# Two attention layers with feed-forwards: the order of transposes, statistics and weight splitting around the middle feed-forward

### What does this kernel compute?

```python
x = x + L0_xattn(layernorm(x), ctx)   # causal self and cross attention, then @ Wp + bp
x = x + L0_ffn(layernorm(x))          # probs = softmax(xf @ Wr.T); h = gelu(xf @ W1 + b1)
                                      # (h @ W2 + b2) * probs[:, eid], eid = 7
x = x + L1_xattn(layernorm(x), ctx, ctx)   # queries, 16 heads of 32, then @ Wo + bo
x = x + L1_ffn(layernorm(x), rhs)     # both sides quantised to int8, product, scales
```

### What was edited?

The `t` transposes of the next turn move between the third and the last `w` group; those of the first turn run ahead of the turns. The `u` transposes are made two before the ninth and two before the tenth hidden group, the queries before the eleventh. VectorE takes the layer norm's statistics of each tile right after the tile is written, not four in a row in front of the norm; the helper `layer_norm` is parted in two. GpSimd's squares follow the tenth hidden group, where they followed the eighth. In the second attention the number of weight pieces that may have been split is limited to the index of the attention chunk.

```diff
@@ -173,7 +173,17 @@
     for t in range(TT):
-        dve.bn_stats(s.stats[:, t, :], x[:, t, :]).then_inc(s.ln_seq, 1)
+        statistics(dve, s, x, t)
+    normalise(dve, s, x, xn, ready, std_done)
+
+
+def statistics(dve, s, x, t):
+    dve.bn_stats(s.stats[:, t, :], x[:, t, :]).then_inc(s.ln_seq, 1)
+
+
+def normalise(dve, s, x, xn, ready, std_done):
+
+
     wait_alone(dve, s.dve_passed, s.ln_seq, ready + TT)
     for t in range(TT):
         dve.bn_aggr(s.mv[:, t, :], s.stats[:, t, :]).then_inc(s.ln_seq, 1)
@@ -1067,7 +1077,7 @@
                     if steps[t][5] == "late":
                         pool.wait_ge(pv_done, t + 1)
                         pool.dma_start(out=exps(t), in_=exps(t - 1), accum_op=ALU.add).then_inc(paired[pair_of[t]], 16)
-                        if product and pieces < product.PIECES:
+                        if product and pieces < min(product.PIECES, steps[t][1]):
                             product.split_piece(pool, const["ident"][:], pieces)
                             pieces += 1
@@ -1218,13 +1228,14 @@
         count = {"y": TT, "t": CT, "r": 1, "f": FT, "w": TT, "u": CT, "q": CT}
-        order = [(k, j) for k in "trfyw" for j in range(count[k])]
+        order = [(k, j) for k in "rfyw" for j in range(count[k])]
+        order[-1:-1] = [("t", j) for j in range(CT)]
         done = {k: s.sem(f"{k}_done") for k in count}
         free = {k: s.sem(f"{k}_read") for k in count}
         hi = {k: s.sem(f"{k}_hi") for k in "tuq"}
         CREDIT = {"u": CT, "q": CT}
-        of_turn = lambda k, i: i + 1 if k == "y" else i - 1 if k in "uq" else i
+        of_turn = lambda k, i: i + 1 if k in "yt" else i - 1 if k in "uq" else i
         nth = lambda k, i, j: CREDIT.get(k, 0) + of_turn(k, i) * count[k] + j + 1
@@ -1347,8 +1358,8 @@
                         out = main[:, g % MAIN, :]
-                        now = [x for x in order[:g][g % MAIN::MAIN] if not (last and x[0] == "y")]
-                        before = [x for x in order[g % MAIN::MAIN] if not first or x[0] == "y"]
+                        now = [x for x in order[:g][g % MAIN::MAIN] if not (last and x[0] in "yt")]
+                        before = [x for x in order[g % MAIN::MAIN] if not first or x[0] in "yt"]
                         if alone:
                             pass
                         elif now:
@@ -1364,7 +1375,7 @@
                         for t in range(TT):
                             mm = pe.transpose(out[:, t * P:(t + 1) * P], xn[:, t, c], const["ident"][:])
                     elif k == "r":
-                        pe.wait_ge(free["t"], nth("t", i, CT - 1))
+                        pe.wait_ge(free["t"], nth("t", i - 1, CT - 1))
                         if first:
                             pe.wait_ge(wl_done, 1 + PARTED)
                         for t in range(TT):
@@ -1396,6 +1407,11 @@
                         for j in range(CT):
                             group(i, k, j, False)
+                def turned(i, alone=False):
+                    pe.wait_ge(s.xn_ready, TT * (2 * i + 2) if i >= 0 else TT)
+                    for j in range(CT):
+                        group(i, "t", j, False, alone=alone)
+
                 def norms(i):
                     pe.wait_ge(sq_done, START + i * CT)
                     pe.wait_ge(norm_read, START + i - 1)
@@ -1404,15 +1420,18 @@
                     mm.then_inc(norm_done, 1)
                 def turn(i, first, last):
-                    pe.wait_ge(s.xn_ready, TT if first else TT * 2 * i)
-                    for k in "tr":
-                        for j in range(count[k]):
-                            group(i, k, j, first)
+                    group(i, "r", 0, first)
                     for j in range(LEAD):
                         group(i, "f", j, first)
                     if not first:
-                        queries(i, 2 * i + 1)
+                        pe.wait_ge(s.xn_ready, TT * (2 * i + 1))
                     for j in range(LEAD, FT):
+                        if not first and j == LEAD + 2:
+                            for n in range(CT):
+                                group(i, "q", n, first)
+                        elif not first and j < LEAD + 2:
+                            for n in range(2):
+                                group(i, "u", 2 * (j - LEAD) + n, first)
                         group(i, "f", j, first)
                     if not first:
                         norms(i)
@@ -1420,6 +1439,8 @@
                         for j in range(TT):
                             group(i, "y", j, first)
                     for j in range(TT):
+                        if j == TT - 1 and not last:
+                            turned(i)
                         group(i, "w", j, first, last)
                 def tail(i):
@@ -1431,6 +1452,7 @@
                 pe.wait_ge(wl_done, 1)
                 for j in range(TT):
                     group(-1, "y", j, True, alone=True)
+                turned(-1, True)
                 over_turns(pe, turn, tail)
             @block.scalar
@@ -1454,8 +1476,8 @@
                     bank = side[:, g % 2, :] if k in "uq" else main[:, g % MAIN, :]
                     if k == "t":
                         act.wait_ge(done["t"], nth("t", i, j))
-                        if j == 0 and not first:
-                            act.wait_ge(done["f"], nth("f", i - 1, FT - 1))
+                        if j == 0 and i >= 0:
+                            act.wait_ge(done["f"], nth("f", i, FT - 1))
                         act.activation(xt[0][:, j, :], bank, ACT.Copy).then_inc(hi["t"], 1)
                     elif k == "u":
                         act.wait_ge(done["u"], (i - 1) * CT + j + 1)
@@ -1491,18 +1513,20 @@
                             group(i, k, j, False)
                 def turn(i, first, last):
-                    for k in "tr":
-                        for j in range(count[k]):
-                            group(i, k, j, first)
+                    group(i, "r", 0, first)
                     if not first:
                         root(2 * i)
                     for j in range(LEAD):
                         group(i, "f", j, first)
                         if j == 3:
                             move(i, first)
-                    if not first:
-                        queries(i)
                     for j in range(LEAD, FT):
+                        if not first and j == LEAD + 2:
+                            for n in range(CT):
+                                group(i, "q", n, first)
+                        elif not first and j < LEAD + 2:
+                            for n in range(2):
+                                group(i, "u", 2 * (j - LEAD) + n, first)
                         group(i, "f", j, first)
                     if first:
                         for z in split_at["y", 0]:
@@ -1511,6 +1535,8 @@
                         root_of_bounds(i - 1)
                     if not last:
                         root(2 * i + 1)
+                        for j in range(CT):
+                            group(i, "t", j, False)
                 def root_of_bounds(c):
                     act.wait_ge(norm_read, START + c + 1)
@@ -1526,6 +1552,8 @@
                 split(0)
                 act.wait_ge(bs_done, 1)
                 root(0)
+                for j in range(CT):
+                    group(-1, "t", j, True)
                 over_turns(act, turn, tail)
             @block.gpsimd
@@ -1551,11 +1579,11 @@
                         pool.tensor_tensor(sq[:, j, :], q[0][:, j, :], q[0][:, j, :], ALU.mult).then_inc(sq_done, 1)
                 def turn(i, first, last):
-                    for j in range(LEAD):
+                    for j in range(LEAD + 2):
                         hidden(i, j, first)
                     if not first:
                         squares(i)
-                    for j in range(LEAD, FT):
+                    for j in range(LEAD + 2, FT):
                         hidden(i, j, first)
                         if j == FT - 4 and not last:
                             add_bias(i + 1)
@@ -1581,7 +1609,7 @@
                         dve.scalar_tensor_tensor(out=wr[1][:], in0=wr32, scalar=WS, in1=wr[0][:], op0=ALU.mult, op1=ALU.subtract).then_inc(wl_done, 1)
                 def norm_of(buf, n):
-                    layer_norm(dve, s, buf, xn, n * LN_SEQ, n + 1)
+                    normalise(dve, s, buf, xn, n * LN_SEQ, n + 1)
                 def group(i, k, j, first):
                     if first:
@@ -1647,41 +1675,48 @@
                         dve.wait_ge(rows_stored, 16 * HG * c)
                     dve.tensor_scalar(rows[:], root_b[:], -1.0 / SHIFT, -SHIFT_MAX, ALU.mult, ALU.max).then_inc(rows_done, 1)
-                def third_norm(i, n):
-
-                    dve.wait_ge(x2_done, START + i * TT)
-                    norm_of(xb, n)
+                def residual(i, j, first):
+
+                    group(i, "y", j, first)
```

(35 more changed lines are left out.)

### Where does the old version spend its time?

How to read it: one execution, slowest core, us unless ns; L and a number is a source line. 1 busy time by engine, 2 the same in 40 slices (tenths; PEclk the granted TensorE clock), 3 DMA queues, 4 the chain that set the end, 5 groups by cost and what they waited for, 6 DMA issues and landing times. The chain is left out here.

```text
span 2253.3 us, 49703 instructions
## 1 busy us (share of the span) xinstructions
PE 2052.2 (91%) x21372; PEld 864.7 (38%) x21372; DVE 1551.1 (69%) x1902; ACT 1398.1 (62%) x1661; POOL 321.5 (14%) x342
## 2 busy tenths in 40 slices
PE   6997899799999999999769899999889999999976
PEld 3443444243434434333334444444323333333322
DVE  4555644388898898998845333332259999999967
ACT  3222322499999999899633212122088999999925
POOL 2323222100000000000012020201032000000003
PEclk9999999899999999999979999999999999999988
DMA  5565436445675674584253101030076777778631
GB/s 167 198 202 200 145 115 191 126 88 115 129 164 114 127 167 110 120 178 105 53 155 113 56 20 56 19 81 19 19 166 147 170 164 169 159 168 173 161 122 75
DMA packets 170842, 283.02 MB, mean 126 GB/s; under 512 B 19114, under 2 KB 121970, under 8 KB 158451
## 3 DMA queue, kind: packets, MB, share of 16 engines
q1 hardware_dynamic: 158082, 188.50, 29.5%
q0 software_dynamic: 12528, 91.23, 20.2%
HBM read 116.89 MB, written 71.50 MB: 84 GB/s over the span
## 5 line engine op out<-in xcount | busy, mean ns | idle before, releaser
L1057 ACT ACTIVATE att_pt<-att_sc 128x1024 f32<-128x1024 f32 (+1 forms) x1216 | 1094.1, 1058 | 41.9 <-PE att_sc L975 14.3
L1097 DVE TENSOR_TENSOR att_acc<-att_acc,att_pt 128x1024 f32<-128x1024 f32 (+2 forms) x752 | 827.9, 1159 | 106.3 <-ACT att_pt L1057 77.6
L971 PE MATMUL att_sc<-keys_ctx_q,keys_ctx_k 97*32 97x512 f16 x8192 | 564.8, 382 | 32.3 <-PEq L378 17.8
L989 PE MATMUL att_po<-att_pt,keys_ctx_v 128*32 128x512 f32 x4096 | 531.3, 594 | 0.0
L971 PEld LDWEIGHTS att_sc<-keys_ctx_q,keys_ctx_k 97*32 97x32 f16 x8192 | 198.4, 96 | 507.5 <-issue 254.8
L1069 POOL DMA_DIRECT2D att_pt<-att_pt x87 | 75.1, 863 | 1050.9 <-PE att_po L989 1050.9
L989 PEld LDWEIGHTS att_po<-att_pt,keys_ctx_v 128*32 128x32 f32 x4096 | 121.7, 110 | 109.3 <-issue 13.4
L1097 DVE TENSOR_TENSOR att_acc<-att_pt 128x1024 f32<-128x1024 f32 (+1 forms) x96 | 109.7, 1183 | 28.5 <-ACT att_pt L1057 25.2
L1615 DVE TENSOR_TENSOR ffn_htl<-ffn_h,ffn_hth 128x512 f16<-128x512 f32 x64 | 48.6, 767 | 97.8 <-POOL ffn_hth L1545 97.8
L971 PE MATMUL att_sc<-keys_own_q,keys_own_k 97*32 97x512 f16 (+3 forms) x1536 | 100.0, 327 | 2.4 <-issue 2.2
L1620 DVE SCALAR_TENSOR_TENSOR ffn_tmp<-ffn_main,ffn_b 128x512 f32<-128x512 f32 x16 | 11.1, 692 | 128.7 <-PE ffn_main L164 128.7
(11 more groups left out here) (255 smaller groups left out, 2629.8 us busy)
## 6 DMA issues: line engine op xcount, KB each, us to landing
att_pt<-att_pt POOLq DMA_DIRECT2D x87, 1024.0 KB, 8.2
VC<-ctx_v SPq DMA_DIRECT2D x16, 1024.0 KB, 4.2
keys_ctx_v<-VC SPq DMA_DIRECT2D x16, 1024.0 KB, 8.9
keys_ctx_k<-KH SPq DMA_DIRECT2D x32, 384.0 KB, 10.3
KH<-ctx_kh SPq DMA_DIRECT2D x16, 512.0 KB, 3.0
KL<-ctx_kl SPq DMA_DIRECT2D x16, 512.0 KB, 4.0
keys_ctx_q<-QH SPq DMA_DIRECT2D x64, 128.0 KB, 10.3
keys_ctx_k<-KL SPq DMA_DIRECT2D x16, 384.0 KB, 9.6
```

The source lines that it names most:

```text
L971: mm = pe.matmul(sc[keys, 2 * (u % SLOTS) + h, cut:CH], seg.k[0:SK, kt // TT, head, kt % TT * P + band * D:kt % TT * P + (band + 1) * D], ...
L989: mm = pe.matmul(po[part, cut:CH], seg.v[:, kt, part], exps(i)[:, h, cut:CH], start=first, stop=last, skip_group_check=True)
L1057: act.activation(exps(i)[:, 2 * pair:2 * pair + 2, cut:CH], sc[:, 2 * (u % SLOTS):2 * (u % SLOTS) + 2, cut:CH], ACT.Exp, scale=EXP_SCALE). ...
L1097: dve.tensor_tensor(a[:, heads, cut:CH], other[:, heads, cut:CH], p[:, heads, cut:CH], ALU.add).then_inc(add_done, 1)
```

### What were the times without the change?

| what | value |
|---|---|
| median time of three runs | 2256.18 us (2256.13 to 2257.64) |
| the profiled execution: own time, span | 2254.97 us, 2253.3 us |
| busy over the span | TensorE 91%, VectorE 69%, ScalarE 62%, GpSimd 14% |
| 1270 to 1375 us: TensorE busy, granted clock | 101.53 of 105 us, 0.97 |
| 1375 to 1495 us: TensorE busy, granted clock | 114.22 of 120 us, 0.96 |
| 1495 to 1612 us: TensorE busy, granted clock | 106.36 of 117 us, 0.94 |
| 1720 to 1800 us, second attention: ScalarE busy | 79.40 of 80 us |

### Did it help?

The edit saved 1.4% of the run time.

The changed kernel takes 2225.01 us, the median of four runs (2222.65 to 2228.05), beside 2256.91 us for the kernel before (four runs, 2256.13 to 2259.9): a ratio of 0.9857, 95% interval 0.9839 to 0.9875, or 32 us less. 2226 us had been forecast. The profiled execution took 2228.05 us, its span is 2226.3 us. TensorE is busy for 92% of it, VectorE for 70%, ScalarE for 63%.

What follows compares the result with a forecast made beforehand. The prediction took the feed-forward stage, between its ends, as bound by TensorE. Stops 16.2, ends 4 and weight pieces 6.7 made 27 us, plus about 3 us of clock: 2226 us, 8 times in 10 between 2215 and 2238.

Steps and rivals of the forecast that it cites:

- The stops: TensorE's waits behind transposes in the feed-forward stage's three steady turns, before router and queries: all 16.2 us removed.
- the query blocks' share: Waits at second-norm transposes and query projection, 6.6 and 5.8 us over four visits: three quarters, 9.3 us, in the turns.
- The clock: Feed-forward stage: fewer gaps leave TensorE's granted clock, 0.94 to 0.97, higher; about 3 us gained, an estimate.
- The ends: Feed-forward stage's start and tail: statistics taken as each tile arrives save 2.0 us each, 4 us together.
- The weight pieces: Second attention: no GpSimd weight split in the first chunk, one in each later chunk; 6.7 us back.
- The rival forecast: Feed-forward turns: interleaved copies delay hidden groups 2.0 us per tile, 48 us against 27 gained, ending at 2277; slower 0.04.

### Why was the prediction right?

**The main cause.** The kernel became 32 us faster because TensorE no longer stops behind its transposes in the three steady turns of the feed-forward stage, and because its clock, but for one spell, therefore no longer falls. Between the first and the last output group the two traces differ by 29.9 us; in that stretch TensorE's idle time fell by 16.2 us (19.4 to 3.2) and its busy time for the same matmuls by 12.8 us (361.60 to 348.76).

**The stops: right, the last digit by luck.** The forecast took every wait for a low part in the steady turns as removed and summed them to 16.2 us. They did go, and the idle time fell by 16.2 us; but the waits were 17.3 us, because the forecast put the query blocks' share at three quarters of a total (9.3 us) where it was 10.4 us, and a new wait of 0.8 us came.

**The clock: the term that was mis-sized.** The forecast counted about 3 us for it, from the mean granted clock of 0.94 to 0.97; it is 13 us. A mean of 0.96 over 381 us hides five spells at half clock behind the transposes' stops, 27.2 us together; TensorE was busy for 24.0 us of them, and half of that is lost work. They stood on the matmuls behind the stops, which were busy and so looked free of loss. That it was the stops is shown: with the old order kept and only the stops filled with 75 matmuls of no use, the three turns fell from 381.5 to 368.3 us, at a granted clock of 1.00. The Trainium skill, page "TensorE: Matmul & The Clock Gate", section "HAM oscillation — how this bites in real kernels", tells of matmuls that run at half clock behind waits for transfers; the trace agrees, with 0.50 granted for 6.8 us behind stops of 2.0 and 1.5 us, here waits for VectorE.

**The order of parts.** With the second transposes and queries alone put back into one block the three turns took 16.9 us more, so that move holds more than half of the gain; 13.0 us are left, as a remainder, for the moved first transposes. By the rows of the kernel before, the shares are nearer 19 and 10 us, an estimate: waits of 10.4 and 6.9 us, and half of the 17.2 and 6.8 us that TensorE was busy at half clock behind them. In the run with the block put back one spell was shorter, and the one in front of the last turn's second product did not come.

**The ends: too much.** 4 us were counted for statistics taken tile by tile, 2 us at the stage's start and 2 at its tail; the start became 0.8 us shorter and the tail 0.4 us, and in three other runs with the same statistics the tail took 28.0 to 28.1 us, as before (28.1). The step that failed is that what the norm's tile gains is gained by the stage. The tail's wait for the normalised tile did fall by 1.8 us (7.2 to 5.4), but the half-rate spell at the tail lasted 10.2 us where it had lasted 6.8, which is where most of that seems to have gone; no run isolates it.

**The weight pieces: right mechanism, not the same in every run.** The forecast gave ScalarE's whole stop of 6.7 us in the second attention back. That attention took 497.3 us before, 499.4 us in the old order with the stops filled, and 497.0 us in the changed kernel with the pieces split early again. With the pieces as the change puts them it took 490.2 us in one execution, that of the kernel with the query block put back (7.1 us less, as forecast), and 495.2 us in that of the changed kernel itself, where a new stop of 3.6 us stood beside one of the later pieces. The step that failed is that a piece in a later chunk costs nothing: VectorE's ten sums beside a piece take 13.5 to 13.7 us, without one 11.4 to 11.5 us. Beside three other pieces of that execution the sums were as slow and no stop followed; the one with the stop also had a wait of 2.09 us for a transfer in front of the sums.

**The sum.** 27 us and 3 us of clock were forecast, 32 us came: the clock's 10 us too little against some 3 us too much for the ends and, in the profiled execution, 4.6 us for the attention. That the total came within 1 us is luck; that it lay in the stops of the three turns was forecast. The rival forecast, that the interleaved copies would hold up the hidden groups at 2.0 us a tile, did not come: of all that moved, one new wait of 0.8 us is seen.

### What carries over to other kernels?

A stop of TensorE of two microseconds can cost more than it lasts, though not each one did here: look at the granted clock of the next few microseconds, not at the mean of the stage, and add half of TensorE's busy time in a half-rate spell to what the removal of the stop is worth. When a transpose, its copy and the reader stand in a row, put any independent matmul group between them; where there is none, even matmuls of no use in the gap pay, here 13 us for 75 of them. An engine that issues transfers should have no long work in front of an issue that others wait for.

### What had not been expected of the hardware

- The transposes themselves did not lower the clock: in the changed kernel the sixteen float32 transposes between two output groups run in 1.9 us, and the granted clock around and behind them (the last figure but two of each window) stays at 1.00:

```profile
1471.95 1.91 PE L1376 MATMUL ffn_main<-const_ident,ffn_xn 128*128 128x128 f32 x16
```

```profile
1450.00:1473.00 23.00, 23.00 (x113) 11.02 (x112) 5.42 (x9) 0.42 (x1) 0.00 (x0) 1.00 0.01 1
1473.00:1478.00 5.00, 5.00 (x28) 2.64 (x27) 3.71 (x6) 2.93 (x5) 0.00 (x0) 1.00 0.01 2
```

- Stops of the same length do not all bring the clock down. The stop of 2.0 us in front of the last turn's second product was followed by 3.4 us at half clock in four of six traces and by none in two; of three router stops of 2.31 us two were. What decides, no run shows.

- GpSimd's piece and VectorE's sums get in each other's way in either direction: ten sums took 13.65 us beside the piece, or the sums took 11.44 us and the piece's first instruction 9.49 us where it otherwise takes 0.94. The Trainium skill, page "GPSIMD Engine Reference", section "1. Specifications", says that GpSimd shares its interfaces to SBUF with VectorE and contends with instructions that have two inputs there. The sums have two, and the numbers agree: with the pieces moved to later chunks the sums of the second to the fifth chunk took 11.4 to 11.5 us. That the interface is the reason, no run isolates.
